# A two-layer LSTM graph convolution: the linear layer computed by rows and in two halves, with node n at partition n/32

## The edit

A node's rows lie together in DRAM for each partition (node n at partition n/32, block n mod 32), in the loads, the table, layer 1's rows and the output. The linear layer is computed by rows in both layers, in two halves: the root term beside the tiles of step 8, the term of h beside the tiles of the last step, two tiles behind. The sum, ReLU and store of layer 1 and the moments of layer 2's layer norm follow each tile there. The two outer halves of the step loop stay loops; steps 8 and 15 stand outside of them. Layer 1's rows are transposed again for the table. The residual sum leaves GpSimd, and the last normalisation is shared among three engines (`normalise`, `deviation`, `moments` and `scales` are as before but for their ranges and waits).

```diff
...
+        def nodes(rows_of):
+            return rows_of.rearrange("(p b) c -> p b c", b=NBLK)
...
+        ROOT_STEP = DEG // 2
+        LAST = DEG - 1
+        SQRT_FIRST = 5
+        NORM = {"act": (0, 1, 2, 5), "pool": (3, 4, 6), "dve": (7,)}
...
-            idx_dram = src.rearrange("(b p t) -> p b t", p=P, t=DEG)
-            sp.dma_start(idx[:, 0:BPT, 0:DEG], idx_dram[:, 0:BPT, :]).then_inc(idx0_loaded, 16)
+            idx_dram = src.rearrange("(p b t) -> p b t", p=P, t=DEG)
+            sp.dma_start(idx[:, 0:BPT, :], idx_dram[:, 0:BPT, :]).then_inc(idx0_loaded, 16)
...
             for k in range(NT):
                 sp.dma_start(x_in[:, k * BPT:(k + 1) * BPT, :],
-                             x[k * TILE:(k + 1) * TILE, :].rearrange("(b p) c -> p b c", p=P)
-                             ).then_inc(x_loaded[k], 16)
+                             nodes(x)[:, k * BPT:(k + 1) * BPT, :]).then_inc(x_loaded[k], 16)
...
                         sp.wait_ge(h1_rows_ready, k + 1)
-                        sp.dma_start(h1_rows[k * TILE:(k + 1) * TILE, :].rearrange("(b p) c -> p b c", p=P),
-                                     h1_out[:, k % H1SLOTS, :].rearrange("p (b c) -> p b c", c=C)
-                                     ).then_inc(h1_stored[k % H1SLOTS], 16)
+                        sp.dma_start(nodes(h1_rows)[:, k * BPT:(k + 1) * BPT, :],
+                                     rows_view(h1_out[:, k, :])).then_inc(h1_stored[k], 16)
...
                     sp.wait_ge(table_evac, layer * NBLK + (m + 1) * HALF)
-                    sp.dma_start(table[layer][m * HALF * P:(m + 1) * HALF * P, :].rearrange("(b p) g -> p b g", p=P),
+                    sp.dma_start(nodes(table[layer])[:, m * HALF:(m + 1) * HALF, :],
                                  rows[:, n % ROWSLOTS, b:b + HALF, :]).then_inc(table_stored[n % ROWSLOTS], 16)
...
+            for k in NORM["pool"]:
+                pool.wait_ge(shift_ready, 1 if k < SQRT_FIRST else 2)
+                for b in range(k * BPT, (k + 1) * BPT):
+                    nc.gpsimd.tensor_scalar(y[:, b, :], y[:, b, :], rstd[:, b:b + 1], shift[:, b:b + 1],
+                                            ALU.mult, ALU.add).then_inc(y_ready_pool, 1)
...
+            def by_rows(v, layer, cols, bank):
+                for b in range(BPT):
+                    for m, (w, part) in enumerate(PARTS):
+                        last = nc.tensor.matmul(ps[:, bank, blk(b)], v(part, b), w[:, layer, WLR, cols],
+                                                start=m == 0, stop=m == 2, skip_group_check=True)
+                return last
+            def root_rows(layer, j):
+                by_rows(lambda part, b: split[:, j, part, blk(b)], layer, slice(C, 2 * C), j % 2 * NQ + G_BANK
+                        ).then_inc(root_psum, 1)
+            def lin_rows(layer, j, bank):
+                by_rows(lambda part, b: (h_hi, h_lo)[part][:, blk(j * BPT + b)], layer, slice(0, C), bank
+                        ).then_inc(lin_psum, 1)
...
+                    if what == "root":
+                        pe.wait_ge(g_ready, tile + 1)
+                        root_rows(layer, j)
+                    if what == "lin" and j >= 2:
+                        pe.wait_ge(g_ready, tile + 1)
+                        lin_rows(layer, j - 2, bank + G_BANK)
             def all_steps(layer):
                 first_step(layer)
-                with pe.Fori(1, DEG) as t:
+                with pe.Fori(1, ROOT_STEP) as t:
                     gates_step(layer, t)
...
+                gates_step(layer, ROOT_STEP, "root")
+                pe.wait_ge(root_ready, (layer + 1) * NT)
+                with pe.Fori(ROOT_STEP + 1, LAST) as t:
+                    gates_step(layer, t)
+                gates_step(layer, LAST, "lin")
+                pe.wait_ge(h_ready, (layer + 1) * TILES - 1)
+                lin_rows(layer, NT - 2, F_BANK)
...
+            for j in range(3):
+                h1_transposed(j)
+            pe.wait_ge(h_ready, TILES)
+            lin_rows(0, NT - 1, NQ + F_BANK)
+            for j in range(3, NT):
+                h1_transposed(j)
             for k in range(NT):
-                pe.wait_ge(h1_ready, k + 1)
-                table_rows(1, k, h1_split, 0)
+                pe.wait_ge(h1_ready, max(4, k + 1))
+                table_rows(1, k)
             pe.wait_ge(table_evac, 2 * NBLK)
-            pe.wait_ge(h1_rows_ready, NT)
             all_steps(1)
...
+            pe.wait_ge(h_ready, 2 * TILES)
+            lin_rows(1, NT - 1, NQ + F_BANK)
...
+                    if last and layer == 1 and j > 0:
+                        act.wait_ge(h32_ready, tile)
+                        nc.scalar.copy(h_hi[:, tl(j - 1)], ps[:, (j - 1) % 2 * NQ + O_BANK, :]).then_inc(hi_ready, 1)
+                    if last and layer == 0 and j >= 3:
+                        h1_relu(j - 3)
...
+            h1_relu(NT - 3)
+            for k in range(3):
+                h1_high(k)
+            h1_relu(NT - 2)
+            h1_relu(NT - 1)
+            for k in range(3, NT):
+                h1_high(k)
             all_steps(1)
...
+            deviation(slice(0, SQRT_FIRST * BPT), SQRT_FIRST * BPT)
+            for k in NORM["act"]:
+                if k == SQRT_FIRST:
+                    deviation(slice(SQRT_FIRST * BPT, NBLK), NBLK)
+                normalise(k)
...
+            def root_sum(layer, j):
+                bank = ps[:, j % 2 * NQ + G_BANK, :]
+                bias_rows = bl_in[:, layer, None, :].to_broadcast([P, BPT, C])
+                dve.wait_ge(root_psum, layer * NT + j + 1)
+                if layer == 0:
+                    nc.vector.scalar_tensor_tensor(rows_view(root(j)), rows_view(bank), 1.0 / Z_SCALE, bias_rows,
+                                                   ALU.mult, ALU.add).then_inc(root_ready, 1)
+                    return
+                nc.vector.scalar_tensor_tensor(rows_view(bank), rows_view(bank), 1.0 / Z_SCALE, bias_rows,
+                                               ALU.mult, ALU.add).then_inc(root_bias, 1)
+                dve.wait_ge(root_bias, j + 1)
+                bs = slice(j * BPT, (j + 1) * BPT)
+                nc.vector.tensor_tensor(x_in[:, bs, :], rows_view(bank), x_in[:, bs, :], ALU.add).then_inc(root_ready, 1)
+            def lin_add(layer, k):
+                bank = ps[:, LIN_BANK[k], :]
+                dve.wait_ge(lin_psum, layer * NT + k + 1)
+                dve.wait_ge(root_ready, (layer + 1) * NT)
+                if layer == 0:
+                    nc.vector.scalar_tensor_tensor(bank, bank, 1.0 / Z_SCALE, root(k), ALU.mult, ALU.add
+                                                   ).then_inc(lin_sum, 1)
+                    return
+                bs = slice(k * BPT, (k + 1) * BPT)
+                nc.vector.scalar_tensor_tensor(y[:, bs, :], rows_view(bank), 1.0 / Z_SCALE, x_in[:, bs, :],
+                                               ALU.mult, ALU.add).then_inc(y_sum, 1)
+            def moments(k):
+                dve.wait_ge(y_sum, k + 1)
+                for b in range(k * BPT, (k + 1) * BPT):
+                    nc.vector.bn_stats(stats[:, b, :], y[:, b, :]).then_inc(stats_ready, 1)
+                for b in range(k * BPT, (k + 1) * BPT):
+                    dve.wait_ge(stats_ready, b + 1)
+                    nc.vector.bn_aggr(mv[:, b, :], stats[:, b, :]).then_inc(mv_ready, 1)
...
+            def state_step(layer, t, what=None):
                 for j in range(NT):
                     tile = layer * TILES + t * NT + j
...
+                    new_c(layer, tile, j)
+                    next_indices(j, t + 1)
                     h_split(tile - 1, (j - 1) % NT)
                     h_start(tile, j)
+                    if what == "root":
+                        root_sum(layer, j)
+            def last_step(layer):
+                for j in range(NT):
+                    tile = layer * TILES + LAST * NT + j
+                    if j == NT - 1 and layer == 0:
+                        h_split(tile - 1, j - 1)
+                    new_c(layer, tile, j)
+                    if layer == 0:
+                        next_indices(j, 1)
+                        if j < NT - 1:
+                            h_split(tile - 1, (j - 1) % NT)
+                    elif j == 0:
+                        h_split(tile - 1, NT - 1)
+                    else:
+                        h_low(tile - 1, j - 1)
+                    if j == NT - 1:
+                        lin_add(layer, j - 2)
+                    h_start(tile, j)
+                    if 2 <= j < NT - 1:
+                        lin_add(layer, j - 2)
+                        if layer == 1:
+                            moments(j - 2)
+                h_split((layer + 1) * TILES - 1, NT - 1)
...
+            lin_add(0, NT - 2)
+            lin_add(0, NT - 1)
+            for k in range(4):
+                h1_low(k)
             for k in range(NT):
-                table_rows(1, k, 0)
+                table_rows(1, k)
```

(188 more changed lines are left out.)

35 lines of the change are left out of this document (10 added, 25 removed).

## The program it belongs to

```
def _sage_conv(x, src, wih, whh, bih, bhh, wl, bl, wr):
    msgs = x[src].reshape(n, d, c)                 # n = 4096, d = 16, c = 128
    aggr = _lstm_last(swapaxes(msgs, 0, 1), wih, whh, bih, bhh)
        # step: g = x_t @ wih.T + h @ whh.T + b;  i, f, gg, o = split(g, 4)
        #       c = sigmoid(f) * c + sigmoid(i) * tanh(gg);  h = sigmoid(o) * tanh(c)
    return aggr @ wl.T + bl + x @ wr.T
h = relu(_sage_conv(x, ...)); out = layernorm(x + _sage_conv(h, ...))
```

## Baseline

| | before |
|---|---|
| median of 3 runs (lowest to highest) | 2653.77 (2653.66 to 2654.69) |
| the profiled execution's own time | 2652.72 |
| its span in the profile | 2650.9 |
| busy: TensorE, VectorE, GpSimd, ScalarE | 2383.6, 2133.2, 1946.8, 1482.0 |
| granted TensorE clock, mean | 0.994 |
| share of the chain that ended last: GpSimd, issue, TensorE | 58%, 35%, 3% |

### One profiled run, no edit

How to read it: one execution, slowest core, us unless ns; L and a number is a source line. 1 busy time by engine, 2 the same in 40 slices (tenths; PEclk the granted TensorE clock), 3 DMA queues, 4 the chain that set the end, 5 groups by cost and what they waited for, 6 DMA issues and landing times.

```text
span 2650.9 us, 42486 instructions
## 1 busy us (share of the span) xinstructions
PE 2383.6 (90%) x14612; PEld 1543.6 (58%) x14612; DVE 2133.2 (80%) x3751; ACT 1482.0 (56%) x2139; POOL 1946.8 (73%) x2062
## 2 busy tenths in 40 slices
PE   7999999999999999999889999999999999999996
PEld 3655555555555555555545555555555555555554
DVE  6988888888888888888788888888888888888887
ACT  3655555555555555555545555555555555555555
POOL 6677777777777777777467777777777777777774
PEclk9999999999999999999999999999999999999998
DMA  8677777777777777777577777777777777777774
GB/s 271 190 210 210 210 210 210 210 210 209 210 210 210 209 210 210 210 210 210 153 232 210 210 210 210 210 210 210 210 210 210 210 209 210 210 210 210 210 210 119
DMA packets 191953, 550.66 MB, mean 208 GB/s; under 512 B 40256, under 2 KB 55232, under 8 KB 191936
## 3 DMA queue, kind: packets, MB, share of 16 engines
q0 software_dynamic: 160768, 524.42, 68.8%
q1 hardware_dynamic: 30352, 25.24, 3.0%
q10 hardware_dynamic: 816, 0.79, 0.1%
HBM read 529.34 MB, written 20.97 MB: 208 GB/s over the span
## 4 chain that ended last, share of the span: by engine, by line
POOL 58%; issue 35%; PE 3%; DMA 2%; DVE 1%; ACT 1%; POOLq 1%; SPq 0%; ACTq 0%; DVEq 0%
POOL rows L280 56%; POOL cg L264 2%; PE ps L342 1%; DMA rows<-table,stage 1%; PE ps L377 1%; DMA idx<-in_src 0%; DVE stage L649 0%; POOLq L274 0%; POOLq L296 0%; PE ps L437 0%; DVE stats L720 0%; PE ps L441 0%; DMA cg<-in_x,idx 0%; DVE h_hi L612 0%; DVE x_in L716 0%
## 5 line engine op out<-in xcount | busy, mean ns | idle before, releaser
L280 POOL DMA_INDIRECT rows<-table,stage x1984 | 1875.4, 945 | 615.9 <-issue 607.0
L377 PE MATMUL ps<-ident,rows 128*128 128x128 f32 x7936 | 1216.3, 276 | 221.1 <-DMA rows<-table,stage 215.3
L377 PEld LDWEIGHTS ps<-ident,rows 128*128 128x128 f32 x7936 | 953.0, 141 | 747.2 <-issue 428.3
L522 ACT ACTIVATE ps<-ps 128x1024 f32<-128x1024 f32 x496 | 500.0, 1008 | 551.2 <-PE ps L342 551.2
L342 PE MATMUL ps<-h_hi,w_hi 128*128 128x512 f16 x2032 | 771.0, 379 | 7.8 <-DVE h_lo L614 6.6
L342 PE MATMUL ps<-h_hi,w_lo 128*128 128x512 f16 x2032 | 770.9, 379 | 0.0
L342 PE MATMUL ps<-h_lo,w_hi 128*128 128x512 f16 x2032 | 770.8, 379 | 0.0
L640 DVE TENSOR_TENSOR fc<-ps,cg 128x512 f32<-128x512 f32 x496 | 342.8, 691 | 404.6 <-ACT ps L522 404.5
L492 ACT ACTIVATE tanc<-cg 128x512 f32<-128x512 f32 x512 | 323.0, 631 | 245.3 <-DVE cg L647 243.2
L528 ACT ACTIVATE ps<-ps 128x512 f32<-128x512 f32 x496 | 288.7, 582 | 248.0 <-PE ps L342 248.0
L647 DVE TENSOR_TENSOR cg<-ps,fc 128x512 f32<-128x512 f32 x496 | 343.2, 692 | 51.6
(11 more groups left out here) (73 smaller groups left out, 403.9 us busy)
## 6 DMA issues: line engine op xcount, KB each, us to landing
rows<-table,stage POOLq DMA_INDIRECT x1984, 3.7
table<-rows SPq DMA_DIRECT2D x32, 512.0 KB, 6.8
x_in<-in_x SPq DMA_DIRECT2D x8, 256.0 KB, 5.1
h_rows<-h_out SPq DMA_DIRECT2D x8, 256.0 KB, 2.3
out<-x_in SPq DMA_DIRECT2D x8, 256.0 KB, 2.3
cg<-in_x,idx POOLq DMA_INDIRECT x32, 6.1
w_in<-in_L_gnn_conv_whh SPq DMA_DIRECT2D x2, 256.0 KB
cg<-h_rows,idx POOLq DMA_INDIRECT x32, 2.7
```

Source lines behind the costliest of these rows:

```text
L280: nc.gpsimd.indirect_dma_start(rows[:, slot, b, :], None, table[layer], bass.IndirectOffsetOnAxis(stage[:, j, b:b + 1].bitcast(u32), 0)).t ...
L377: last = nc.tensor.matmul(ps[:, bank + q, blk(b)], rows[:, slot, b, blk(q)], ident[:, :], start=b == 0, stop=False, is_transpose=True, ski ...
L522: nc.scalar.activation(ps[:, bank:bank + 2, :], ps[:, bank:bank + 2, :], ACT.Sigmoid, scale=1.0 / Z_SCALE).then_inc(fi_ready, 1)
```

## A guess before measuring

GpSimd's back-to-back indirect DMA gathers were taken to set the time in the steps. Gains of about 11 us between the layers, 15 at the end and 3 at the start sum to 29: 2625 us, range 2616 to 2636.

## Measured

Faster: a run takes 1.1% less time than it did.

| | before | changed |
|---|---|---|
| median (lowest to highest, 4 runs each) | 2653.79 (2653.66 to 2654.69) | 2625.12 (2622.41 to 2627.04) |
| ratio, 95% interval | | 0.989 (0.9877 to 0.9903) |
| the profiled execution, and its span | 2652.72, 2650.9 | 2622.41, 2620.6 |

One number that stands above has to be set right first. There are 131072 neighbour indices for 4096 nodes, which is 32 neighbours a node and not 16. So each layer has 32 steps, 0 to 31, and the 1984 table gathers are 31 steps of 32 blocks in two layers. What is called step 8 above, with the root term, is step 16 (`DEG // 2`), and the last step is step 31.

A forecast was written before the change was run, and what follows sets the result against it.

The forecast's parts named there:

- The steps are set by GpSimd's gathers: In the steps, GpSimd's indirect DMAs run back to back, 5.0 us a tile; the change leaves all 1984 as they are.
- The gap gives back 11 us: Between the layers, GpSimd's wait after layer 1's last h shrinks to about 6.5 us; the last step lengthens by perhaps 2.
- The end gives back 15 us: From last h to end, about 12 of 23.5 us stay; dropping GpSimd's sums gives some 5.5, a fuller step costs 2.
- The start gives back 3 us: At the start, the index load GpSimd waited 3.83 us for becomes contiguous, counted as 3 us gained.
- The root term costs nothing: In the mid-layer step, added matmuls and one or two 0.69 us VectorE operations a tile cost nothing, as GpSimd runs ahead.
- The strongest way to the other side: In the four unrolled steps, added work stalls GpSimd 1.5 us at 32 tiles: 48 us lost, 2673 us; slower had chance 0.03.

## Afterwards

### Why the prediction was right

The change took the kernel from 2653.79 to 2625.12 us; 2625 had been forecast. The main cause is that the h term of the linear layer now runs beside the tiles of the last step, and with it, for all but the last tiles, the sum, ReLU and store of layer 1 and the sum and layer norm moments of layer 2. With that work put back as a stage of its own behind the last step (and with it the PSUM banks and the share of ScalarE in layer 2's last step that serve it), and all else left changed, the kernel took 2640.78 us: 15.7 of the 28.7 us hang on it.

- *The steps are set by GpSimd's gathers, and the change can act only where their chain is interrupted.* This held. There are 1984 of them at 945 ns in both profiles, and the gain of 30.3 us between the profiled spans lies in three places: the start (4.3), the gap between the layers (13.0) and the stretch behind the last gather (15.1), less 2.1 us lost in the steps.
- *The gap gives back 11 us: 13 behind the last h, less 2 for a longer last step.* It gave 13.0. GpSimd's idle gap went from 31.45 to 18.48 us; from layer 1's last h to the next gather it was 19.5 and is 5.0, which is 14.5, and the last step grew by 1.5. With the h term behind the last step the gap was 27.27, so 8.8 us of it hang on the overlap. The 4.2 that are left go with the root term's move, the product by rows and the layout, and were not parted; the layout alone moved the gap by 0.6.
- *The end gives back 15 us, 5.5 of them from the sum on GpSimd.* From the last gather's start to the end it was 41.78 us and is 26.66, so 15.1. Without GpSimd's eight sums (and so without layer 2's linear bias) the kernel before took 2647.87 us, 5.8 less, and that stretch 35.10: in the profiles the sums cost 6.7, of which 5.4 ahead of the last h. In the kernel before a VectorE copy of 128x4 integers began at 2613.50 and ended at 2620.02, just when GpSimd's eight sums ended (2610.16 and 9.83 us). The Trainium skill says, in "SBUF — State Buffer", "Who interferes with whom", that VectorE and GpSimd share a port pair under an exclusive lock, that copies are among the VectorE instructions that can enter a mode which needs it, and that whoever issues first gets the pair for the whole instruction while the other fully blocks. The trace agrees that the copy was held: it takes 0.16 us once GpSimd is done and stood for 6.52. But it stood through more than five sums of 1.23 us and not one alone, and no run here shows which mode the copy was in. The changed kernel does without both, since layer 2's last step makes no such copy any more. Most of the rest is the overlap: with the h term behind the last step the end is 8.1 us longer than in the changed kernel.
- *The start gives back 3 us through a contiguous index load.* The term was a little small, 4.3 us in the profile, and the load named was not what held the start. The index wait fell from 3.83 to 1.97 us; but GpSimd stood idle once more behind it, where it waits for the table's stores ahead of its first table gather, for 5.43 us before and 2.63 after. The layout also let the sync queue issue six loads of x sooner, in 3.39 us instead of 10.94 with the layout alone (4.80 in the changed kernel), and so the table's stores began at 20.68 instead of 24.45 (20.12 in the changed kernel). With the layout alone the kernel took 2648.09 us, 5.6 less (by the interval, 2.4 to 7.4); the changed kernel without it took 2628.00.
- *The root term costs nothing in the step beside whose tiles it runs, because four slots let GpSimd run ahead.* This step failed, by a small size. (The prediction calls it step 8; with 32 neighbours a node it is step 16.) At the end of layer 2's step 16 TensorE waited 5.57 us for the last root sums; the slots of rows came free late, and GpSimd lost 2.25 us, and 0.51 at that place in layer 1. In two other runs with the root term in that step, one with the old layout and one with the h term behind the last step, GpSimd lost 3.6 and 5.5 us there; in the kernel before and in two runs without it, none.
- *The strongest way to the other side, 1.5 us of stall in each of 32 unrolled tiles,* did not come about. GpSimd lost no time in the tiles themselves, only at the end of step 16.

The sum of the terms was 29 us; the profiled spans give 30.3 and the medians 28.7. That the median fell within 0.2 us of the forecast is partly luck: the start gave 1.3 us and the gap 2.0 more than was counted, the steps lost 2.1 that were not, and the four runs of the changed kernel lie between 2622.41 and 2627.04.

What was not tried is step 16 without its wait at the end, so that the 2.25 us belong to that wait is read from the traces alone. Nor were the root term's move, the product by rows and the normalisation shared among three engines run by themselves. If the parts add up, 1.6 to 4.3 us are left for them: 28.7 less 15.7 for the overlap, 5.8 for GpSimd's sums and 2.9 to 5.6 for the layout.

### What to carry to other kernels

Where one engine's chain sets the pace, look for the places where it stands still, and price a change there only: here three gaps held the whole gain, while TensorE's busy share hardly moved (90% and 91%). Work that runs tile by tile behind the last step of a recurrence can go behind the tiles of that step instead, if the other engines have room beside the pacing one. Here that cut the way from layer 1's last h to the next gather from 15.4 us to 5.0, for a last step 1.6 us longer, and the end by 8.1 us. A wait for all tiles at the end of an added stage drains the pipeline: count how long the pacing engine's buffers last against it.

### What the runs showed of the hardware

- In the one case here, a VectorE copy that began beside GpSimd's elementwise sums waited for all of the sums that were queued (6.52 us), not for the one under way.
- GpSimd's indirect DMA of 128 rows took as long with rows of 512 bytes as with rows of 2 KB: 943 ns for layer 1's rows and 945 ns for the table's in the changed kernel, each time with about 0.30 us to the next.
- The time to issue loads depended on how the same bytes were cut: six loads of 256 KB took 9.75 to 10.94 us in 512-byte rows (the three kernels with the old layout) and 3.39 to 4.80 in 2 KB rows (the three with the new one). The median time from issue to landing of all eight loads was longer with the long rows, 7.9 to 8.7 us against 5.1 to 5.3, and the start was sooner all the same.
- While TensorE waited 5.57 us at the end of step 16 its granted clock fell: it was 0.66 of full speed (2.4 GHz) on the mean from 2003 to 2007 us, 0.50 (1.2 GHz) from 2007 to 2011, when TensorE worked again, and back at 0.98 from 2011 to 2015:

```profile
2003.00:2007.00 4.00, 0.00 (x0) 0.00 (x0) 3.81 (x7) 0.63 (x1) 2.87 (x4) 0.66 0.74 211
2007.00:2011.00 4.00, 3.77 (x13) 2.48 (x14) 0.00 (x0) 0.00 (x0) 3.00 (x4) 0.50 0.72 202
2011.00:2015.00 4.00, 4.00 (x27) 2.84 (x26) 2.31 (x5) 2.40 (x4) 2.66 (x3) 0.98 0.75 226
```

The columns are the stretch and its length, the busy time of TensorE, its weight loads, VectorE, ScalarE and GpSimd, the granted clock, the DMA share and GB/s.
